# Cross-attention with feed-forward: the pair of 64-row products moved behind the next slot's first transpositions, and queries projected into a bank of scores

**Profile.** One profiled execution on the slowest core, in us unless ns is written; L12 is line 12 of the kernel. 1 busy time (PEld: TensorE's weight loads), 2 busy tenths in 40 slices (PEclk: granted clock), 3 DMA queues, 4 the chain that ended last, 5 costly groups with the idle time before them and its releaser, 6 DMA issues.

```text
span 249.4 us, 6455 instructions
## 1 busy us (share of the span) xinstructions
PE 240.3 (96%) x2474; PEld 179.4 (72%) x2474; DVE 186.9 (75%) x471; ACT 190.4 (76%) x481; POOL 182.3 (73%) x226
## 2 busy tenths in 40 slices
PE   7988999999999999999999999999999999999973
PEld 3456777777778787777778787778777877777763
DVE  1688788888889868668888668678888668777345
ACT  3799888998887868896888658988688668986320
POOL 1848899977999559987589566855588675946952
PEclk9999999999999999999999999999999999999998
DMA  6960000013000010000002000000000000000000
GB/s 185 266 183 11 12 3 0 3 34 64 3 0 3 12 25 0 3 0 3 3 0 55 0 1 4 3 0 3 3 0 17 8 3 1 1 3 3 3 21 21
DMA packets 6142, 5.98 MB, mean 24 GB/s; under 512 B 640, under 2 KB 4736, under 8 KB 6112
## 3 DMA queue, kind: packets, MB, share of 16 engines
q1 hardware_dynamic: 5440, 4.26, 6.3%
q0 software_dynamic: 560, 1.11, 2.2%
q10 hardware_dynamic: 112, 0.20, 0.3%
HBM read 3.93 MB, written 0.52 MB: 18 GB/s over the span
## 4 chain that ended last, share of the span: by engine, by line
PE 89%; DVE 4%; ACT 2%; DMA 2%; POOL 1%; issue 1%; POOLq 0%; DVEq 0%
PE pv_bank L833 23%; PE score_bank L803 17%; PE ptr_lo L820 10%; PE ptr_hi L839 4%; PE ptr_hi L820 4%; PE ptr_lo L737 4%; PE proj_bank L786 4%; PE pv_bank L779 2%; PE proj_bank L775 2%; PE proj_bank L774 2%; PE pv_bank L780 2%; PE ptr_hi L854 2%; DMA x_sb<-in_x 2%; PE ptr_hi L862 1%; PE ptr_lo L738 1%; PE ptr_lo L739 1%
## 5 line engine op out<-in xcount | busy, mean ns | idle before, releaser
L292 POOL TENSOR_TENSOR probs<-probs,rden 128x512 f32<-128x512 f32 x125 | 127.3, 1040 | 47.6 <-DVE rden L592 47.4
L447 ACT ACTIVATE probs<-score_bank,negmax 128x512 f32<-128x512 f32 x128 | 87.9, 687 | 12.7 <-DVE negmax L587 12.7
L587 DVE TENSOR_REDUCE negmax<-score_bank 128x1 f32<-128x512 f32 x128 | 84.2, 680 | 0.7
L602 DVE COPY probsT<-ptr_hi 128x512 f32<-128x512 f32 x63 | 43.2, 686 | 25.7 <-PE ptr_hi L820 25.7
L833 PE MATMUL pv_bank<-probsT,values 128*64 128x256 f32 x496 | 60.4, 385 | 0.0
L820 PEld LDWEIGHTS ptr_lo<-ident,probs 64*128 64x128 f32 x504 | 38.8, 138 | 10.7 <-issue 4.8
L833 PEld LDWEIGHTS pv_bank<-probsT,values 128*64 128x64 f32 x496 | 32.8, 136 | 15.6
L820 PE MATMUL ptr_lo<-ident,probs 64*128 64x64 f32 x504 | 42.0, 223 | 1.2 <-POOL probs L292 0.7
L820 PE MATMUL ptr_hi<-ident,probs 64*128 64x64 f32 x504 | 42.4, 224 | 0.0
L820 PEld LDWEIGHTS ptr_hi<-ident,probs 64*128 64x128 f32 x504 | 38.9, 138 | 0.8
L453 ACT ACTIVATE probsT<-ptr_lo 128x512 f32<-128x512 f32 x63 | 37.4, 593 | 2.4 <-PE ptr_lo L820 2.1
(11 more groups left out here) (176 smaller groups left out, 381.7 us busy)
## 6 DMA issues: line engine op xcount, KB each, us to landing
ctx_sb<-in_ctxT SPq DMA_DIRECT2D x1, 576.0 KB, 8.4
wq_sb<-in_Wq SPq DMA_DIRECT2D x2, 256.0 KB, 5.1
wo_sb<-in_Wo SPq DMA_DIRECT2D x1, 512.0 KB, 9.4
w_sb<-in_w SPq DMA_DIRECT2D x2, 256.0 KB, 7.8
wk_sb<-in_Wk SPq DMA_DIRECT2D x2, 192.0 KB, 5.0
wv_sb<-in_Wv SPq DMA_DIRECT2D x2, 192.0 KB, 5.0
x_sb<-in_x SPq DMA_DIRECT2D x1, 384.0 KB, 6.7
ctx_hi<-ctx_hi POOLq DMA_DIRECT2D x3, 128.0 KB, 2.4
```

What stands on the lines that cost most here:

```text
L292: nc.gpsimd.tensor_tensor(probs[:, u % 2, i, :], probs[:, u % 2, i, :], rden[:, u % 2, i:i + 1].to_broadcast([P, NK]), ALU.mult).then_inc( ...
L447: nc.scalar.activation(probs[:, u % 2, i, :], score_bank[i][:, :], ACT.Exp, bias=negmax[:, u % 2, i:i + 1], accum_out=den[:, u % 2, i:i + ...
L587: nc.vector.tensor_reduce(negmax[:, u % 2, i:i + 1], score_bank[i][:, :], AX_X, ALU.max, negate=True).then_inc(maxed, 1)
L602: nc.vector.tensor_copy(probsT[:, u % 2, :, :, cols(2 * qt + 1, DH)], src[:, :].rearrange("k (h t q) -> k h t q", h=2, t=KT)).then_inc(hi_ ...
```

**Timings so far.**

- time, median of 3 runs: 251.81 us (251.74 to 252.12)
- the profiled execution: its own time, and its span: 251.2 us, 249.4 us
- granted TensorE clock, mean: 0.997
- TensorE (PE) busy: 240.3 us, 96%
- VectorE (DVE) busy: 186.9 us, 75%
- ScalarE (ACT) busy: 190.4 us, 76%
- GpSimd (POOL) busy: 182.3 us, 73%
- the chain that ended last: PE 89%, DVE 4%, ACT 2%, DMA 2%, others 3%

**Reference program.**

```python
x = x + xattn(layernorm(x), ctx_768, Wq, Wk, Wv, Wo, bo)
x = x + ffn(layernorm(x), w1[0], b1[0], w2[0], b2[0], gamma, beta)

def xattn(x, context, Wq, Wk, Wv, Wo, bo):          # 4x256x128, 4x512x96
    q, k, v = x @ Wq, context @ Wk, context @ Wv    # 16 heads of 64
    attn = softmax(einsum('bhid,bhjd->bhij', q, k) * 64 ** -0.5)
    return einsum('bhij,bhjd->bhid', attn, v) @ Wo + bo

def ffn(tgt, w1, b1, w2, b2, gamma, beta):          # the first expert alone has weight 1
    x = tgt + relu(tgt @ w1 + b1) @ w2 + b2
    return layernorm(x) * gamma + beta
```

**Patch.** The two 64-row products of slot u - 1 (`rest_of_both`) are issued in slot u, behind its first group of transpositions and ahead of its scores. The queries of units 3 and up are projected into `score_bank[0]`, once the exponential has read that bank, and the first transpositions of a slot wait for `ptr_lo` being copied and no longer for the queries' low part. ScalarE copies the first transposed group ahead of the piece of values in the slots behind a pair. In slots without row work VectorE takes the second reciprocal ahead of the copy of the second transposed group.

```diff
--- before.py
+++ after.py
@@ -198,6 +198,15 @@
         def y_bank(fb):
 
             return proj_bank if fb == LAST - 1 else ptr_hi
+
+        def q_bank(u):
+
+            return ptr_lo if u == 2 else score_bank[0]
+
+        def has_rows(u):
+
+            b, p = divmod(u, PAIRS)
+            return u in XT_SLOTS or b > 0 and bool(p in OUT_SLOTS or hidden_of(u) or has_second_layer(u))
 
         def xT_bank(g):
             return pv_bank if g == 0 else ptr_hi
@@ -492,12 +501,16 @@
                 b, p = divmod(u, PAIRS)
                 fb = b - 1
                 more = u + 1 < UNITS
+                behind = stacked(u - 1)
+                if behind:
+                    keep_transposed(u, 0)
                 if u > 0 and has_piece(u - 1):
                     _, half, kt = piece_of(u - 1)
                     keep_values(piece_number(u - 1), half, kt)
                 if not more:
                     keep_attn(u - 1)
-                keep_transposed(u, 0)
+                if not behind:
+                    keep_transposed(u, 0)
                 if u + 2 < UNITS:
                     keep_k_hi(u + 2)
                 if more:
@@ -516,7 +529,7 @@
                 if more and rows_slot:
                     exp_tile(u + 1, 2)
                 if u + 2 < UNITS:
-                    keep_q_hi(u + 2)
+                    keep_q_hi(u + 2, q_bank(u + 2))
                 if u == 0:
                     exp_tile(1, 2)
                 if u in XT_SLOTS:
@@ -674,16 +687,20 @@
                     row_rden(u + 1, 0)
                 if more:
                     row_max(u + 1, 2)
+
+                early = more and u > 0 and not has_rows(u)
+                if early:
+                    row_rden(u + 1, 1)
                 keep_transposed(u, 1, ptr_hi if more else score_bank[3])
-                if more:
+                if more and not early:
                     row_rden(u + 1, 1)
                 if u == 0:
-                    keep_q_lo(2)
+                    keep_q_lo(2, q_bank(2))
                 if more:
                     row_max(u + 1, 3)
                     row_rden(u + 1, 2)
                 if 0 < u and u + 2 < UNITS:
-                    keep_q_lo(u + 2)
+                    keep_q_lo(u + 2, q_bank(u + 2))
                 if u in XT_SLOTS:
                     keep_xT_lo(XT_SLOTS[u])
                 if more:
@@ -896,7 +913,9 @@
                     pe.wait_ge(v_kept, 1)
                 else:
 
-                    pe.wait_ge(q_lo_made, min(u + 2, UNITS))
+                    pe.wait_ge(lo_kept, 2 * u)
+                    if u == 1:
+                        pe.wait_ge(q_lo_made, 3)
 
                     pe.wait_ge(hi_kept, 2 * u)
                     if u == 2:
@@ -912,6 +931,8 @@
                     if fb >= 0 and has_second_layer(u - 1) and fb < LAST - 1:
                         pe.wait_ge(y_made, fb + 1)
                 transpose_probs(u, 0)
+                if stacked(u - 1):
+                    rest_of_both(u + 2, *piece_of(u - 1))
                 scores(u + 1)
                 pe.wait_ge(lo_kept, 2 * u + 1)
                 pe.wait_ge(hi_kept, 2 * u + 1)
@@ -928,16 +949,19 @@
                     pe.wait_ge(v_kept, 2)
                     value_piece(0, 0, 2, pv_bank)
                 if u + 2 < UNITS:
-                    pe.wait_ge(lo_kept, 2 * u + 2)
                     if u == 0:
+                        pe.wait_ge(lo_kept, 2)
                         pe.wait_ge(wq_lo_made, 1)
+                    else:
+
+                        pe.wait_ge(exped, 4 * (u + 1) + 1)
                     if u + 2 == 4:
                         pe.wait_ge(wq_rest, 2)
                     if (u + 2) % PAIRS == 0:
                         pe.wait_ge(xT_lo_made, (u + 2) // PAIRS + 1)
-                    project_q(u + 2, ptr_lo)
-
-                if u == 1 or u in XT_SLOTS or fb >= 0 and (p in OUT_SLOTS or hidden_of(u) or has_second_layer(u)):
+                    project_q(u + 2, q_bank(u + 2))
+
+                if u == 1 or has_rows(u):
                     pe.wait_ge(hi_kept, 2 * u + 2)
                 if u == 1:
                     pe.wait_ge(wv_rest, 1)
@@ -990,7 +1014,6 @@
                         if half == 0:
                             pe.wait_ge(ctx_shifted[vb], 2 * 16)
                         most_of_piece(vb, half, kt)
-                        rest_of_both(u + 3, vb, half, kt)
                     else:
                         value_piece(vb, half, kt, pv_bank)
```

**After the run.** The edit hardly moved the run time (+0.43%).

| | before | after |
|---|---|---|
| median time | 251.79 us (251.07 to 253.69, 16 runs) | 252.62 us (252.16 to 254.0, 16 runs) |
| ratio after / before | | 1.0043, 95% interval 1.0026 to 1.0059 |
| span of the profiled execution | 249.4 us | 251.3 us |
| TensorE waiting between 60 and 230 us | 0.00 us | 2.31 us |

The change made the kernel slower by 0.43%, about 1.1 us. The forecast was 1.3 us faster. The totals of the page hardly say why: TensorE's busy time is 0.5 us lower than before.

The account below looks back on a forecast made before the run. The prediction took TensorE's own sequence to bound the kernel from the seventh slot on. Each of 21 moved pairs was to save 0.06 us, 1.3 us in all, giving 250.5 us, range 249.5 to 251.9 us.

Parts of the forecast that it names:

- What bounds the kernel: From the seventh slot on: TensorE, 89% of the chain of waits, held inside the slots by no other engine's semaphore.
- The sum of one slot: Last wide product to second scores: 0.84 us to the pair, 0.31 us after it, 0.23 us between scores; 0.06 us less.
- twenty-one pairs give 1.3 us: Slots with a moved pair: each saves 0.06 us, counted for all 21, giving 1.3 us less.
- The search for new waits: Transpositions, starting 0.33 us earlier, need GpSimd's second normalised tile: just in time; ScalarE has about 0.3 us idle to lose.
- It is worth nothing: Slot's head: the queries' other bank removes a wait, but steady slots waited for nothing there, so no gain.
- The strongest way to a slower kernel: In 21 slots late ScalarE and VectorE hold the scores' banks 0.15 us, net loss 0.09 us each; slower had chance 0.12.

**Why the prediction was wrong.**

The kernel became slower, by 0.43% (252.62 against 251.79 us), because in nine of the 21 slots (passes of the loop) whose pair was moved, the pair had been covering a wait. There, TensorE uses the bank `ptr_hi` for a hidden layer (4 slots), transposed rows (3) or a transposed x (2) late in the slot, and the next slot's first transpositions write that bank again, so they wait until ScalarE or VectorE has read it. Before the change the pair, the two 64-row products for the keys and the piece of values, ran during that time. After it TensorE idles 0.2 to 0.3 us in each, 2.3 us in all between 60 and 230 us, where it had idled 0.0, and does the pair afterwards.

**What bounds the kernel.** The prediction said TensorE, held by no other engine. That was right for the kernel before to within a few hundredths of a microsecond: TensorE was busy for all of the 170 us from 60 to 230 us. It does not say that no wait is near; work of TensorE can stand exactly where a wait would be.

**The sum of one slot.** The prediction took 1.44 us from the last wide product to the second scores before, and 0.84 + 0.31 + 0.23 = 1.38 us after. Measured after, in a slot with nothing to wait for: 1.38 us. The 12 slots with nothing to wait for became 0.66 us shorter in sum, 0.055 us each, against 0.06 us forecast. The Trainium skill, in "TensorEngine Tiling (Array Packing)", section "Key Properties", says that changing the tiling mode drains TensorE; the trace agrees in so far as the first 64-row instruction starts 0.32 to 0.33 us after the last wide one, whichever it is, where a like product follows after 0.23 us. The change has this step as often as before.

**The step that failed: "twenty-one pairs give 1.3 us".** The gain of a slot with nothing to wait for was multiplied by all 21. Nine had a wait under the pair. The lengths of slots that follow are distances from one projection of queries to the next. Against a kernel with the queries' bank and the earlier reciprocal but no pair moved, they became longer by 0.47 us (two slots, transposed x), 0.70 us (three, rows) and 0.94 us (four, hidden), 2.11 us in all, 0.23 us each. With the pair moved in the 12 others alone, the 21 slots took 149.43 us against 150.24 before; with it moved in the nine alone, they took 152.02 us, and the kernel 254.15 us against 251.59 us. With all 21 moved and the hidden layer's ReLUs shared by ScalarE and VectorE in two banks, the four hidden slots went from 29.51 to 28.06 us, and the kernel took 251.28 us; in the other five the wait was not taken away with the pair moved. The Trainium skill, in "PSUM — Partial Sum Buffer", section "PSUM bank collisions raise a hardware error", says that two engines must not be at one bank in the same partitions at once; the kernel with the shared ReLUs therefore put the second half into `ptr_lo`. No run here shows a collision.

**The search for new waits.** The prediction looked for one behind the pair's move in GpSimd's normalisation, and in ScalarE's and VectorE's load. The first was in time, as it said: in the slot that it took as its example GpSimd's product ended 0.35 us ahead of the transpositions after the change. The prediction took this condition from a slot without other work. The readers of `ptr_hi`, which stand in the code as conditions at the slot's head, were not looked at, although a row of before shows them tight: with the pair in place, the first transposition behind a hidden layer still came 0.37 us after the pair instead of 0.33 us, 0.26 us behind the end of the ReLU. The list of waits did not show this, because the pair still counted as busy then; the earlier start of the transpositions turned it into idle time.

**"It is worth nothing"**, said of the queries' bank and the waits. With these and the earlier reciprocal kept, but no pair moved and ScalarE's copies in the order of before, the kernel took 251.12 us against 251.59 us, a ratio of 0.9978 (0.9966 to 0.999). Of 0.36 us gained in the slots, 0.32 us lies behind the transposed rows, where a gap of 0.24 us ahead of the second transpositions is gone. A wait for the normalised tile, ended sooner by the earlier reciprocal, fits it; no run tried the reciprocal alone. This gain partly hid the loss: those three slots look 0.38 us longer than before and are 0.70 us longer than without the pair's move.

**The strongest way to a slower kernel.** The prediction saw keys and piece, kept later, hold up the scores in all 21 slots, to 253.7 us. That did not happen: the 12 slots where nothing waits for `ptr_hi` all became shorter.

The account closes: +2.11 us for nine slots, -0.65 us for 12, and -0.36 us for the rest of the change make +1.10 us, and 0.43% of 251.8 us is 1.08 us. Open is the head of the program. In the profiled executions of the six kernels, one each, the loop's first projection of queries started between 18.69 and 19.77 us, and the rest outside the 21 slots agreed to 0.04 us. The input x, whose loads were not changed, reached VectorE between 4.80 and 5.78 us, but the two do not go together: 4.80 us went with 19.44 us, and 5.36 us with 18.95 us. One profile per kernel does not say whether such differences belong to the kernel or to the execution.

Open is also a second group of times. Ten of the 40 executions of kernels with pairs moved had a mean granted clock of 0.989 or 0.990 and took 1.0 to 2.3 us longer than the others of the same kernel by their medians; none of the 12 without a pair moved had such a clock, nor any of the 29 of the kernel before. Of a further 16 of the kernel before, whose clocks are not on record, one took 253.69 us. Whether moving the pair brings this on is not shown. It does bear on two comparisons. With the pair moved in the 12 slots alone, the six executions at 0.996 and above had a median of 250.6 us against 251.59 us before, where its 21 slots are 0.81 us shorter. With it moved in the nine alone, the two at 1.00 took 2.1 us more than before, where the slots account for 1.8 us; the median of all four was 2.6 us more.

**What to carry to other kernels.**

An instruction of the bounding engine that looks free to move may be what covers a wait. Before moving it, read for every kind of slot when the condition behind it comes true (in this kernel the end of the bank's last reader plus the 0.25 us until TensorE starts), and move it only where that moment lies ahead of the new start. Then multiply the gain by those slots alone.

**What the runs showed of the hardware that was not expected.**

In all nine waits after the change, from the end of the ScalarE or VectorE instruction to the start of the transposition that waited for it TensorE took 0.25 to 0.26 us (ReLU ending at 111.47, transposition at 111.72; the copy of x ending at 74.12, transposition at 74.38). That is more than the gain of four moved pairs (0.055 us each).

```profile
73.71 0.41 DVE L581 TENSOR_TENSOR xnT_lo<-ptr_hi,xnT_hi 128x256 fp32r<-128x256 f32 x1
...
74.38 0.24 PE L837 MATMUL ptr_lo<-ident,probs 64*128 64x64 f32 x1 [0.31 <-DVE xnT_lo L581]
```
